# A four-layer graph network: split operands on 128 partitions against plain float32 on 64, and another order of transposes and scores

## What was changed

The features, the query and the weights become plain float32. The data and the weights are still present twice, on partitions 0 to 63 and 64 to 127, and every product of features with weights becomes one matmul over 64 rows; the row half is chosen by the parity of the PSUM bank that it writes. Remainders, their subtractions and semaphores go; the turned input lands directly in `feats`. In the row layers all four chunks of transposes come before the scores.

```diff
-        feat_high = sb("feat_high", [P, N], F32R)
-        feat_low = sb("feat_low", [P, N], F32R)
-        query = sb("query", [P, 2, N], F32R)
+        feats = sb("feats", [P, N])
+        query = sb("query", [P, 2, N])
...
+        def row_half(b):
+            return slice(b % 2 * D, (b % 2 + 1) * D)
...
-                pe.matmul(over, weights, feat_high[:, group_cols(g)], start=True, stop=False)
-                pe.matmul(over, weights, feat_low[:, group_cols(g)], start=False, stop=True).then_inc(prep_prods[layer], 1)
+                half = row_half(wide_bank_at(layer, g))
+                weights = mix_w[half, 0, :] if layer == ATTEND else wide[layer][half]
+                pe.matmul(over, weights, feats[half, group_cols(g)], start=True,
+                          stop=True).then_inc(prep_prods[layer], 1)
...
-                dve.tensor_tensor(feat_low[:, group_cols(g)], features(layer, g), feat_high[:, group_cols(g)].bitcast(F32),
-                                  ALU.subtract).then_inc(prep_low[layer], 1)
...
+            half = row_half(own_bank_at(layer, g))
             for t in range(g * GROUP, (g + 1) * GROUP):
-                cols = slice(t * P, (t + 1) * P)
-                pe.matmul(own_place(layer, t), feat_high[:, cols], own_w[layer][:], start=True, stop=False)
-                mm = pe.matmul(own_place(layer, t), feat_low[:, cols], own_w[layer][:], start=False, stop=True)
+                mm = pe.matmul(own_place(layer, t), feats[half, t * P:(t + 1) * P], own_w[layer][half],
+                               start=True, stop=True)
...
# attention layer: scores, next query, order
-                        pe.matmul(ps[:, cols], own, feat_high[:, cols], start=True, stop=False)
-                        mm = pe.matmul(ps[:, cols], own, feat_low[:, cols], start=False, stop=True)
+                        mm = pe.matmul(ps[:, cols], own[row_half(up)], feats[row_half(up), cols], start=True, stop=True)
...
-                pe.matmul(at, weights, feat_high[:, group_cols(m % G)], start=True, stop=False)
-                pe.matmul(at, weights, feat_low[:, group_cols(m % G)], start=False, stop=True).then_inc(q_made, 1)
+                half = row_half(r.at["query", m])
+                pe.matmul(at, mix_w[half, r.head(n) + 1, :], feats[half, group_cols(m % G)], start=True,
+                          stop=True).then_inc(q_made, 1)
...
-                transposes(n, range(0, r.chunks - 1))
+                transposes(n, range(0, r.chunks))
                 scores(n + AHEAD[layer])
-                transposes(n, range(r.chunks - 1, r.chunks))
                 next_query(n)
...
# cosine layer: scores
-                        for first, feats in ((True, feat_high), (False, feat_low)):
-                            pe.matmul(ps[:, at + up * BANK:at + (up + 1) * BANK], scaled[:, n * P:(n + 1) * P],
-                                      feats[:, cols], start=first, stop=False, skip_group_check=True)
+                        half = row_half(up)
+                        pe.matmul(ps[:, at + up * BANK:at + (up + 1) * BANK], scaled[half, n * P:(n + 1) * P],
+                                  feats[half, cols], start=True, stop=False, skip_group_check=True)
```

More of the change, by code:

```diff
@@ L6 @@
 F32 = mybir.dt.float32
-F32R = mybir.dt.float32r
 U8 = mybir.dt.uint8
@@ L115, in build @@
         bv_mean = sb("bv_mean", [P, D])
-        wide = [sb(f"wide{layer}", [P, P], F32R) for layer in range(2)]
-        own_w = [sb("own_w0", [P, D + 2], F32R), sb("own_w1", [P, D + 2], F32R), sb("own_w2", [P, HEADS], F32R)]
-        mix_w = sb("mix_w", [P, HEADS, P], F32R)
+        wide = [sb(f"wide{layer}", [P, P]) for layer in range(2)]
+        mix_w = sb("mix_w", [P, HEADS, P])
         query_bias = sb("query_bias", [P, HEADS])
@@ L130, in build @@
         ba_cols, cos_cols = kept_cols("ba"), kept_cols("cos")
+        own_w = [w0_sb[:, D:2 * D + 2], w1_sb[:, 0:D + 2], wv_sb[:, C:C + HEADS]]
         nodes = [node_bufs[:, layer % 2] for layer in range(4)]
         mask_f = mask[:, :, :].bitcast(FP8)
-        held = tmp_b[:, :, :].rearrange("p t d -> p (t d)")
+        held_rows = tmp_b[:, :, :].rearrange("p t d -> p (t d)")
         free_turned = turned[:, 0].rearrange("p a b -> p (a b)")
@@ L139, in build @@
         inverse = [folded_in[:, :], mixed[:, :, :].rearrange("p t d -> p (t d)")]
-        x_rows = probs_t[:, 2, 0:N]
         upper_sb = tmp_a[:, :, :].rearrange("p t d -> p (t d)")[0:D, 0:upper_width]
@@ L162, in group_cols @@
             return slice(g * BANK, (g + 1) * BANK)
-        low_rows = slice(D, P)
+        def row_half(b):
+            return slice(b % 2 * D, (b % 2 + 1) * D)
         wide_made = [bank(6)[:, 0:P], bank(7)[:, 0:P]]
@@ L172, in build @@
         evened = sem("evened")
-        halved = sem("halved")
-        low_made = sem("low_made")
+        wide_copied = sem("wide_copied")
         kept_landed = sem("kept_landed")
@@ L185, in begin_sync @@
             sp.dma_start(lower_sb, lower_weights).then_inc(lower_landed, 16)
-            sp.dma_start(x_rows, x_turned).then_inc(turned_x_landed, 16)
+            sp.dma_start(feats[:], x_turned).then_inc(turned_x_landed, 16)
             sp.dma_start(nodes[0].rearrange("p t d -> p (t d)"), x).then_inc(x_landed, 16)
@@ L217, in begin_scalar @@
             act.wait_ge(computed, 1)
-            act.activation(wide[0][:], wide_made[0], ACT.Copy).then_inc(halved, 1)
+            act.activation(wide[0][:], wide_made[0], ACT.Copy).then_inc(wide_copied, 1)
             act.wait_ge(kept_landed, 16)
@@ L225, in begin_scalar @@
             act.wait_ge(computed, 3)
-            act.activation(wide[1][:], wide_made[1], ACT.Copy).then_inc(halved, 1)
+            act.activation(wide[1][:], wide_made[1], ACT.Copy).then_inc(wide_copied, 1)
             act.wait_ge(evened, 1)
-            act.activation(own_w[0][:], w0_sb[:, D:2 * D + 2], ACT.Copy).then_inc(halved, 1)
-            act.activation(own_w[1][:], w1_sb[:, 0:D + 2], ACT.Copy).then_inc(halved, 1)
             act.activation(line_bias[:, 2:3], line_bias[:, 1:2], ACT.Copy, scale=-SHRINK)
@@ L242, in begin_vector @@
             dve.tensor_tensor(centering[:], centering[:], ident[:], ALU.add).then_inc(centering_made, 1)
[L244 to L251, removed]
             dve.wait_ge(kept_landed, 16)
@@ L260, in build @@
         mix_made = sem("mix_made")
-        mix_even = sem("mix_even")
-        mix_high = sem("mix_high")
+        mix_copied = sem("mix_copied")
         def mix_weights_tensor(pe, h):
@@ L281, in mix_weights_scalar @@
             act.activation(wv_sb[:, C:C + HEADS], ps[:, BANK + 4:BANK + 8], ACT.Copy,
-                           scale=-GAT_SLOPE * scale).then_inc(mix_even, 1)
+                           scale=-GAT_SLOPE * scale)
             act.activation(head_const[:], ps[:, BANK + 8:BANK + 12], ACT.Copy, scale=-GAT_SLOPE * scale)
             act.activation(mix_w[:, :, :], bank(0).rearrange("p (h e) -> p h e", h=HEADS), ACT.Copy,
[L285 to L294, removed]
+                           scale=-SHRINK * scale).then_inc(mix_copied, 1)
         PREPARE_STEPS = 5
@@ L300, in build @@
         prep_feats = sems("prep_feats", 4)
-        prep_high = sems("prep_high", 4)
-        prep_low = sems("prep_low", 4)
+        prep_held = sems("prep_held", 4)
+        prep_scaled = sem("prep_scaled")
         prep_prods = sems("prep_prods", 4)
         prep_wide = sems("prep_wide", 4)
-        prep_rest = sems("prep_rest", 4)
+        prep_rest = sem("prep_rest")
         own_made = sems("own_made", 4)
@@ L317, in features, with wide_bank_at @@
         def features(layer, g):
-            if layer == NODES:
-                return x_rows[:, group_cols(g)]
             return bank((6, 7, 4, 5)[g] if layer == ATTEND else g)
         def wide_bank(layer, g):
-            return bank({NODES: 2 + g, ATTEND: g, COSINE: 4 + g}.get(layer, 4 + g % 2))
+            return bank(wide_bank_at(layer, g))
+        def wide_bank_at(layer, g):
+            return {NODES: 2 + g, ATTEND: g, COSINE: 4 + g}.get(layer, 4 + g % 2)
         def prepare_tensor(pe, layer, g, f):
@@ L333, in prepare_tensor @@
                     pe.wait_ge(row_sems[NODES].added, len(row_of[NODES].groups))
-                feats = features(layer, g)
+                turned_feats = features(layer, g)
                 for t in range(GROUP):
                     for hf in range(2):
-                        mm = pe.matmul(feats[hf * D:(hf + 1) * D, t * P:(t + 1) * P], nodes[layer][:, g * GROUP + t, :],
+                        mm = pe.matmul(turned_feats[hf * D:(hf + 1) * D, t * P:(t + 1) * P], nodes[layer][:, g * GROUP + t, :],
                                        ident[:], start=True, stop=True)
@@ L353, in prepare_tensor @@
                     return
-                pe.wait_ge(prep_high[layer], g + 1)
-                pe.wait_ge(prep_low[layer], g + 1)
                 if layer == NODES:
-                    pe.wait_ge(low_made, 1)
```

(104 more changed lines are left out.)

## The computation

```python
# layer 0: rank-one scores, softmax over rows
Wh = h @ W; e = leaky_relu((Wh@a0)[:, :, None] + (Wh@a1)[:, None, :], 0.2)
h_prime = softmax(where(adj > 0, e, NEG_INF), -1) @ Wh + h @ W_res       # elu, layer norm
# layer 1: rank-one scores, softmax over columns (axis 1)
logits = leaky_relu(f1[:, None, :] + f2[:, :, None], 0.01)
ret = einsum('bij,bjf->bif', softmax(where(adj > 0, logits, NEG_BIG), 1), seq_fts)
# layer 2: four heads of attention, averaged
scores = leaky_relu(einsum('bhno,bhmo->bhnm', q, k) / 8, 0.2) + mask
out = leaky_relu(mean_h(softmax(scores, -1) @ v), 0.2)
# layer 3: cosine scores, softmax over columns
cos = beta * (x @ x.T) / (norm2 @ norm2.T + bias)
out = softmax(cos + (1 - adj) * -1e9, 1).T @ x                            # as bnm,bmd->bnd
x = _layernorm(x + layer(x))                                               # after every layer
```

## Baseline

| | |
|---|---|
| time, median of 3 (lowest to highest) | 712.35 us (711.3 to 712.5) |
| the profiled execution's own time | 713.39 us |
| its span on the slowest core | 711.6 us |
| busy over the span: TensorE / VectorE / ScalarE | 642.3 / 565.5 / 577.8 us |
| busy in 330 to 450 us (attention layer): TensorE / VectorE / ScalarE | 120.00 / 95.86 / 97.84 us |
| busy in 620 to 700 us (cosine layer): TensorE / VectorE / ScalarE | 72.73 / 75.77 / 75.96 us |
| TensorE granted clock in those two stretches | 1.00 / 0.94 |
| chain of work that ended last: TensorE / ScalarE / VectorE | 56% / 8% / 7% of the span |

### One profiled run, no edit

The page is one execution under the profiler, slowest core; times in us unless marked ns, Lnnn a source line. Parts: engine busy times, 40 slices in busy tenths (PEclk is TensorE's granted clock), DMA queues, the critical chain, the costliest instruction groups (busy, mean ns, idle before and its releaser), DMA issues.

```text
span 711.6 us, 11536 instructions; the slowest of 8 cores (704.4 to 711.6 us)
## 1 busy us (share of the span) xinstructions
PE 642.3 (90%) x4556; PEld 461.9 (65%) x4556; DVE 565.5 (79%) x1015; ACT 577.8 (81%) x627; POOL 15.9 (2%) x29
## 2 busy tenths in 40 slices
PE   3788787878879999999999999999999997889995
PEld 2766565734358777777777777777777775645542
DVE  2797896689778887888788877887878886599994
ACT  3899984599759987887887878878878883899993
POOL 5100000000000000000000000000000001000000
PEclk9999998589999999999999999999999999789998
DMA  9995000000000000000000000000000000000001
GB/s 168 90 83 43 1 2 0 1 1 1 1 1 0 1 1 1 1 1 1 2 0 2 1 1 1 1 1 1 2 1 1 1 1 1 1 1 0 1 1 29
DMA packets 5141, 8.05 MB, mean 11 GB/s; under 512 B 2464, under 2 KB 2464, under 8 KB 4960
## 3 DMA queue, kind: packets, MB, share of 16 engines
q0 software_dynamic: 2304, 4.20, 7.4%
q1 hardware_dynamic: 2640, 2.66, 1.4%
q10 hardware_dynamic: 144, 0.46, 0.2%
HBM read 19.38 MB, written 0.52 MB: 28 GB/s over the span
## 4 chain that ended last, share of the span: by engine, by line
PE 56%; ACT 8%; DVE 7%; issue 2%; DVEq 0%
PE ps L857 17%; PE ps L840 17%; PE ps L820 8%; PE ps L821 8%; ACT probs L1214 3%; ACT probs L1217 2%; ACT probs_t L1221 2%; PE ps L870 2%; PE ps L1179 2%; DVE folded_in L1313 1%; DVE probs_t L1297 1%; DVE mixed L1313 1%; PE ps L337 1%; DVE probs L1021 1%; DVE feat_low L394 0%
## 5 line engine op out<-in xcount | busy, mean ns | idle before, releaser
L1032 DVE COPY turned<-ps 128x512 f32<-128x512 f32 x224 | 147.2, 687 | 60.4 <-PE ps L840 59.5
L857 PE MATMUL ps<-turned,node_bufs 128*64 128x256 f32 x1280 | 155.4, 385 | 6.2 <-ACT folded_in L953 6.2
L857 PEld LDWEIGHTS ps<-turned,node_bufs 128*64 128x64 f32 x1280 | 86.5, 136 | 54.6 <-issue 18.3
L820 PE MATMUL ps<-feat_high,query 128*128 128x512 f32 x256 | 107.0, 418 | 0.9 <-DVE query L452 0.3
L821 PE MATMUL ps<-feat_low,query 128*128 128x512 f32 x256 | 101.2, 395 | 0.0
L943 ACT ACTIVATE turned<-ps 128x512 f32<-128x512 f32 x96 | 56.0, 606 | 43.6 <-PE ps L840 43.6
L840 PE MATMUL ps<-ident,probs_t 128*128 128x128 f32 x688 | 90.1, 276 | 1.4 <-ACT probs_t L935 1.3
L840 PEld LDWEIGHTS ps<-ident,probs_t 128*128 128x128 f32 x688 | 76.4, 141 | 21.5 <-issue 8.8
L935 ACT ACTIVATE probs_t<-probs_t 128x2048 f32<-128x2048 f32 x43 | 86.4, 2010 | 0.9
L840 PE MATMUL ps<-ident,probs 128*128 128x128 f32 x592 | 79.9, 282 | 6.7 <-ACT probs L935 5.6
L840 PEld LDWEIGHTS ps<-ident,probs 128*128 128x128 f32 x592 | 67.8, 144 | 23.9 <-issue 10.4
(11 more groups left out here) (182 smaller groups left out, 919.8 us busy)
## 6 DMA issues: line engine op xcount, KB each, us to landing
mask<-in_adj POOLq DMA_DIRECT2D x16, 256.0 KB, 34.3
probs_t<-in_x_turned SPq DMA_DIRECT2D x1, 1024.0 KB, 12.3
node_bufs<-in_x SPq DMA_DIRECT2D x1, 512.0 KB, 16.9
out<-tmp_a SPq DMA_DIRECT2D x4, 128.0 KB, 2.0
kept_sb<-in_kept ACTq DMA_DIRECT2D x1, 454.0 KB, 4.3
tmp_a<-in_upper SPq DMA_DIRECT2D x1, 256.0 KB, 16.4
tmp_b<-in_lower SPq DMA_DIRECT2D x1, 161.0 KB, 5.0
tmp_b<-in_biases SPq DMA_DIRECT2D x1, 130.0 KB, 19.8
```

What stands on the lines that cost most here:

```text
L820: pe.matmul(ps[:, cols], own, feat_high[:, cols], start=True, stop=False)
L857: mm = pe.matmul(ps[half:half + D, O0:O0 + 2 * P], nodes[layer][:, j, :], turned[:, p % 2, j, :], start=(j < 2), stop=(j >= T - 2))
L1032: dve.tensor_copy(turned[:, p % 2, c * GROUP:(c + 1) * GROUP, n % 2 * P:(n % 2 + 1) * P], bank(r.at["turn", n, c]).rearrange("p (a b) -> p ...
```

## A guess before measuring

The prediction took TensorE, in the attention layer, to bound the kernel where most of the change acts. Its sum was 712.35 - 3 + 3 + 3 + 2 - 6 - 7, about 704 us, 8 times in 10 between 690 and 732.

## Measured

The edit cost 2.4% of the run time.

The changed kernel takes 729.46 us (median of 4 runs, 725.55 to 730.21) against 712.03 us before: 1.0235 times as long, 95% interval 1.0196 to 1.0273. It is slower by about 17 us, which is clear of the noise; whether it is more than 2% the interval leaves open. 704 us had been forecast. Some executions, of any of these kernels, are some per cent slower with a lower granted clock on one die, and the medians given here leave them out.

What follows compares the result with a forecast made beforehand.

Steps and rivals of the forecast that it cites:

- TensorE bounds the attention layer: Attention layer: TensorE is busy throughout, its own work makes up the 5.52 us tile, and ScalarE and VectorE have slack.
- Row halves overlap as column halves do, so a tile's scores take about 1.87 us: Attention scores: 64-row matmuls run side by side like the product's column halves, about 1.87 us instead of 1.92.
- the way to 850 us: Strongest slower case: row halves don't overlap, scores take twice 1.87 us, 80 tiles x 1.8 us bring about 850 us.
- half of the overlap: Milder slower case for the scores: row halves overlap only half as much, kernel at about 745 us.
- a gain of 3 us over 64 tiles: Attention layer: shorter scores save 0.05 us in each of 64 tiles, -3 us.
- The change of the array's shape and the wait of the last transposes: 3 us in all: Attention tiles: one more shape change, and last transposes waiting for the first chunk's copy, +0.05 us per tile, +3 us.
- Twelve lone queries, +0.3 us each, 3 us: Attention layer: each of the 12 later queries loses its partner half, about +0.3 us each, +3 us.
- Split operands gone from start and passages: 13 us: Narrow records off the path at start and line layer, -6 us; copies and subtractions at start and three passages, -7 us.
- The cosine layer, +2 us: Cosine layer: 32 short bursts, each with an added change of the array's shape, +2 us.

## Review

### Why the prediction was wrong

The forecast was 704 us, 8 us faster; the kernel takes 729.46 us. **The main cause: in the attention layer TensorE sets the time of a tile, and plain float32 on 64 rows made its chain of tiles longer. Counted from the first product burst of the layer to the 62nd, the chain took 356.0 us before and 373.0 us after; with the narrow operands and the old order it took 376.1 us, and the kernel 728.94 us, the whole loss without any change of order.** The transposes in one run have a price too: put alone into the kernel before, they made it 721.71 us and the chain 362.3 us (+6.4 us). From there the narrow operands add 10.6 us, and they go again when the operands go back: with the attention scores and queries back on 128 rows the changed kernel took 716.55 us, and its chain 362.3 us. The two do not simply add: from the old order, the narrow operands cost 20.1 us, of which the new order gives 3.1 us back.

- *TensorE bounds the attention layer.* Right, but for the waits named below. The tile was put at 5.52 us, with 0.43 us for the last four transposes; that is their time in front of a fold. In front of a product they took 0.53 us, and a plain tile 5.62 us. VectorE lost 27 us of work over the kernel, and inside the tile chain that moved nothing: two kernels with the new order and 128-row operands, one with the subtractions and one without, both took 362.3 us for it.
- *Row halves overlap as column halves do, so a tile's scores take about 1.87 us.* The overlap is right, and the way to 850 us, one half after the other, was not taken: 1.91 us for eight records, where one query's two records alone took 0.87 us. (With half of the overlap the forecast's own terms come to about 775 us, not the 745 us that it gave.) The size was 0.04 us short, most of the 0.05 us that the next step counted as a gain. The Trainium skill, "TensorEngine Tiling (Array Packing)", section Key Properties, says that tiles of the array work independently; the 1.91 us agree, as four times 0.87 us would be 3.5 us.
- *That is a gain of 3 us over 64 tiles.* There was no gain. By starts the scores took 1.92 us before and 1.91 us after; by ends, as the chain of waits counts, the eight fp32r records took 8 x 0.23 = 1.85 us and the new scores 1.92 us. The plain tile, which doesn't depend on where a burst is cut, grew from 5.62 to 5.73 us. Of the 0.11 us, 0.03 came with the order alone (5.65 us); the rest fell away when the scores alone went back to 128 rows (5.66 us).
- *The change of the array's shape and the wait of the last transposes: 3 us in all.* This is the step that failed most. An added change of shape cost 0.11 to 0.2 us where the runs could price one: a plain tile with the narrow operands 5.84 us in the old order and 5.73 us in the new one, which has one change less; a fold 1.92 us behind 64-row scores and 1.73 us behind transposes or 128-row scores; a query 1.05 us between other shapes and 0.87 us behind scores of its own. The Trainium skill, in the same section, says that changing the tiling mode drains TensorE; these differences agree with it. And the wait is not a small one in every tile but a large one in few: after each of the 12 queries ScalarE has the query's copy in front of the exponential and the copy of the first chunk, and the last chunk, no longer shielded by the scores, makes the tile 0.37 us longer. That is 4.4 us. Up to the first product it is 3.2 us more on the slowest cores (23.6 to 26.8 us; 2.5 us in the mean), while the layer fills; 2.7 us of it came with the order alone (26.3 us). Scores, shape and wait together had been put at nothing net (-3 + 3); the runs show 6.4 us in the plain tiles, 4.4 us behind the queries and 3.2 us ahead of the first product, 14 us in all, and 1.5 us more for the folds, which the forecast had left out.
- *Twelve lone queries, +0.3 us each, 3 us.* Too low: 0.85 us instead of 0.46 us, 4.7 us. A plain float32 matmul with nothing on the other row half took 0.87 us, nearly as long as two that share the array take together (0.96 us, half of the scores' 1.91). The Trainium skill, "FP8 and Floating Point Precision", section TensorE Precision Notes, gives true FP32 four passes. If one fp32r record of 0.23 us is taken for one pass, which is an assumption, four are 0.92 us, an estimate near the 0.87 us.
- *Split operands gone from start and passages: 13 us.* Far too high: the start gained 2.6 us (in the mean of the cores it is 126.8 to 128.6 us in the four traces without the split and 130.0 and 130.6 us in the two with it), the line layer nothing (+0.3 us), the passage into the cosine layer 3.8 us on the slowest core (3.4 us in the mean). There it was real, as the chain of before shows, where VectorE's pairs of remainders stood one behind the other:

```profile
601.80 0.76 DVE query L391
602.56 0.03 issue
602.59 0.69 DVE feat_low L394
603.28 0.03 issue
603.31 0.76 DVE query L391
604.07 0.03 issue
604.10 0.69 DVE feat_low L394
```

  After the change, one copy of 0.69 us stands there. The 24.4 us of narrow records, of which 6 us had been put on the path, were a sum of busy time; before, they were issued about every 0.21 us or faster, beside ScalarE's and VectorE's work for the first tiles.
- *The cosine layer, +2 us.* TensorE did pay, 4.90 to 5.12 us from one product to the next where it doesn't wait, but the layer's time did not grow (101.1 and 101.0 us): until its last bursts, the chain of waits runs through ScalarE and VectorE there.

Put together for the attention stage: +17.0 us in the chain of tiles, +3.2 us ahead of it, -3.8 us behind it, which is +16.4 us on the slowest cores of the two traces, where the tiles were read, and, within a few tenths, the +16.2 us of the mean.

Undoing the order does not mend it. In the changed kernel the old order takes as long (728.94 us): it removes the wait after queries and shortens the filling (2.4 us in the mean of the cores), and adds a change of shape to every tile (5.84 us). With 64-row scores the two orders cost the same; with 128-row operands the new one costs 9.7 us (721.71 against 712.0 us).

### What to carry to other kernels

Count a whole repeating tile, from a burst's start to the same burst's start in the next tile, before splitting it: the same eight scores were 1.92 us by starts and 1.85 us by ends, and those 0.07 us are more than the 0.05 us of gain that was forecast for them. In a stretch where one engine sets the pace, an operand that frees the other engines buys nothing, and each place where the array changes shape, or where half of it stays empty, has to be priced on its own. Before moving work together in a queue, look at what the piece being moved was hiding: the scores, 1.85 us of TensorE's time, stood between the third chunk and the fourth, which needs the first one's bank, and no tile behind a query was longer for that until they were moved. And try two changes apart before sharing a loss between them: here the price of each depends on whether the other is there.

### What the runs showed of the hardware that was not expected

An added change between 128 rows and 64 rows cost TensorE 0.11 to 0.2 us, at a granted clock of 1.00; a fold's price shows that it goes with the rows and not with the type (1.73 us behind transposes and behind 128-row fp32r scores, 1.92 us behind 64-row scores). Two fp32r matmuls over 128 rows (2 x 0.23 us for 512 columns) and one plain float32 matmul over 64 rows with a partner on the other half (0.96 us for two in parallel, half of 1.91 us) come out within 4% of each other per product, 0.46 and 0.48 us; without a partner the float32 one takes 0.87 us.
